# Building the sort's one-hots and the aggregation's masks eight columns at a time in a graph network with experts

### What does this kernel compute?

```python
xl = layernorm(x)
msg = edge_weight[:, None] * xl[src_or_dst_index]          # one row of 256 per edge
aggr = segment_sum(msg, edge_row, num_segments=3125)       # edges 50,000
aggr = aggr + (1.0 + eps) * xl
h = relu(relu(aggr @ W1 + b1) @ W2 + b2)
x = x + normalise(h) * scale + offset
# then: layernorm, top-2 of 8 experts, each a 256 -> 1024 -> 256 block with gelu
```

### Which lines change?

The chunks become 80, 104, 104 and 103 columns, so that every chunk starts at a multiple of eight. VectorE builds one-hots for eight columns in one operation (`sort_batch`), with the column as the innermost dimension, and writes the second payload word of the eight itself; ScalarE writes the first. The masks of eight steps are built by a compare and a multiplication (`sw_batch`) instead of one fused operation a step. Keys, lanes and weights are held in f16 for this. Buffers and leads grow accordingly. The loads of table words no longer check their bounds at run time. The one-hots of the ranking are turned round in the same way. GpSimd fills three constant tables more. The weight conversions of the last chunk stand five steps apart rather than in pairs one step apart.

```diff
-    CH = (79, 104, 104, EC - 287)
+    CH = (80, 104, 104, EC - 288)
     NCH = len(CH)
+    HB = 8
     T0 = [sum(CH[:c]) for c in range(NCH)]
-    SN = [-(-(C + NB - 1) // 4) * 4 for C in CH]
+    SN = [-(-(C + NB - 1) // HB) * HB for C in CH]
     RG = 20
     RING = 32
-    LEAD = 6
-    SWR = 8
+    LEAD = 2 * HB
+    SWB = 3
     LAG = 5
-    SR = 8
+    SR = 2 * HB
     PACK = 4
...
-        epay = f32view(Wall, at, EC * PAY).rearrange("p (c k) -> p c k", k=PAY)
-        e16 = f32view(Wall, at, EC * PAY).bitcast(F16).rearrange("p (c k two) -> p c k two", k=PAY, two=2)
-        at += EC * PAY
-        lo_hot = f32view(Wall, at, SR * P // 2).bitcast(F16).rearrange("p (s n) -> p s n", s=SR)
-        at += SR * P // 2
+        at += at % 2
+        pay = [f32view(Wall, at + k * (EC + 1), EC) for k in range(2)]
+        pay_h = [w.bitcast(F16).rearrange("p (c two) -> p c two", two=2) for w in pay]
+        at += 2 * (EC + 1)
+        lane_h, step_h = (f32view(Wall, at + k * (EC + 1) // 2, (EC + 1) // 2).bitcast(F16) for k in range(2))
+        at += EC + 1
+
+        lo_hot, hi_hot = (f32view(Wall, at + k * SR * P // 2, SR * P // 2).bitcast(F16)
+                          .rearrange("p (s n c) -> p s n c", s=2, c=HB) for k in range(2))
+        at += SR * P
...
+        Sw = RB[:, NT * D - SWF:NT * D].bitcast(F16).rearrange("p (s k n c) -> p s k n c", s=SWB, k=2, c=HB)
+
+        rep = RB[:, NT * D - SWF - TABF - REPF:NT * D - SWF - TABF].bitcast(F16).rearrange("p (n c) -> p n c", c=HB)
...
-        CONV_AT = {8 + (SN[-1] - 10) // 11 * (j // 2) + j % 2: j for j in range(len(CONV))}
+        CONV_AT = {6 + (SN[-1] - 12) // 11 * (j // 2) + 5 * (j % 2): j for j in range(len(CONV))}
...
+            link(pool.iota(iota_i[:, 0:HB * P], [[1, P], [0, HB]], base=P, channel_multiplier=0))
+            link(pool.tensor_copy(rep, iota_i[:, 0:HB * P].rearrange("p (n c) -> p n c", c=HB)))
+            pool.nop().then_inc(const_done, 1)
+            link(pool.tensor_copy(own_rep, own_h.rearrange("p (b a) -> p b a", a=1).to_broadcast([N2, NB, RG])))
+            link(pool.tensor_copy(blk_rep, iota_h[:, 0:NB].rearrange("p (b a) -> p b a", a=1).to_broadcast([P, NB, RG])))
...
             def sort_step(c, k):
                 n, s = T0[c] + k, (T0[c] + k) % SR
-                pe.wait_ge(sort_built, n + 1)
                 pe.wait_ge(words_built, n + 1)
+                if n % HB == 0:
+                    pe.wait_ge(sort_built, n // HB + 1)
                 if c and k == 0:
                     pe.wait_ge(idx_out, c)
                 if k == 0:
...
                            start=True, stop=False, skip_group_check=True)
                 for j in range(PAY):
                     half = lo_word[:, s, j // 2, :].bitcast(F16).rearrange("p (n two) -> p n two", two=2)[:, :, 1 - j % 2]
-                    m = mm(bank[0][:, j * P:j * P + SN[c]], half, hi16[:, s, 0:SN[c]],
+                    m = mm(bank[0][:, j * P:j * P + SN[c]], half, hi_hot[:, n // HB % 2, 0:SN[c], n % HB],
                            start=False, stop=k == CH[c] - 1, skip_group_check=True)
                 m.then_inc(sort_mm, 1)
...
-                    words[h] = pe.value_load(slot_tab[0:1, h:h + 1], min_val=0, max_val=RING ** PACK - 1)
+                    words[h] = nc.s_assert_within(pe.value_load(slot_tab[0:1, h:h + 1]), min_val=0, max_val=RING ** PACK - 1,
+                                                  skip_runtime_bounds_check_because="a word holds PACK slots of the ring")
...
-                mm(o, Sw[:, n % SWR, 0, :], ring[:, bass.ds(at, D)], start=True, stop=False)
-                mm(o, Sw[:, n % SWR, 1, :], ring[:, bass.ds(at, D)], start=False, stop=False)
-                mm(o, Sw[:, n % SWR, 0, :], ring[:, bass.ds(at + D, D)], start=False, stop=True).then_inc(agg_mm, 1)
+                high, low = (Sw[:, n // HB % SWB, k, :, n % HB] for k in range(2))
+                mm(o, high, ring[:, bass.ds(at, D)], start=True, stop=False)
+                mm(o, low, ring[:, bass.ds(at, D)], start=False, stop=False)
+                mm(o, high, ring[:, bass.ds(at + D, D)], start=False, stop=True).then_inc(agg_mm, 1)
...
             def words(n):
 
-                s = n % SR
-                act.wait_ge(hot_built, n + 1)
-                for k in range(2):
-                    last = act.activation(lo_word[:, s, k, :], lo_hot[:, s, :], ACT.Copy, scale=epay[:, n, 2 + k:3 + k])
-                last.then_inc(words_built, 1)
+                act.wait_ge(hot_built, n // HB + 1)
+                act.activation(lo_word[:, n % SR, 0, :], lo_hot[:, n // HB % 2, :, n % HB], ACT.Copy, scale=pay[0][:, n:n + 1]
+                               ).then_inc(words_built, 1)
 
             def sw_low(n):
 
-                act.wait_ge(sw_hi, n + 1)
-                act.activation(Sw[:, n % SWR, 1, :], Sw[:, n % SWR, 0, :], ACT.Copy, scale=rec_r[:, n:n + 1]).then_inc(sw_built, 1)
+                act.wait_ge(sw_hi, n // HB + 1)
+                act.activation(Sw[:, n // HB % SWB, 1, :, n % HB], Sw[:, n // HB % SWB, 0, :, n % HB], ACT.Copy,
+                               scale=rec_r[:, n:n + 1]).then_inc(sw_built, 1)
...
-                dve.tensor_tensor(e_oh[c % 2][:, cols[0]:cols[-1] + 1, :],
-                                  blk_h[:, c0:c0 + n].rearrange("p (t a) -> p t a", a=1).to_broadcast([P, n, NB]),
-                                  iota_h[:, 0:NB].rearrange("p (a b) -> p a b", a=1).to_broadcast([P, n, NB]),
+                number = blk_rep[:, :, 0:n] if c else iota_h[:, 0:NB].rearrange("p (b a) -> p b a", a=1).to_broadcast([P, NB, n])
+                dve.tensor_tensor(e_oh[c % 2][:, :, cols[0]:cols[-1] + 1], number,
+                                  blk_h[:, c0:c0 + n].rearrange("p (a t) -> p a t", a=1).to_broadcast([P, NB, n]),
                                   ALU.is_equal).then_inc(oh_built, 1)
...
-                link(dve.tensor_copy(epay[:, c0:c0 + C, 0], pos_j[:, 0:C]))
+                link(dve.tensor_scalar(lane_h[:, c0:c0 + C], pos_j[:, 0:C], float(P), None, ALU.add))
                 link(dve.tensor_scalar(pos_j[:, 0:C], pos_i[:, 0:C], 7, P - 1, ALU.arith_shift_right, ALU.bitwise_and))
                 link(dve.tensor_scalar(pos_i[:, 0:C], pos_i[:, 0:C], SHIFT, None, ALU.arith_shift_right))
-                link(dve.tensor_tensor(epay[:, c0:c0 + C, 1], pos_j[:, 0:C], pos_i[:, 0:C], ALU.add))
+                link(dve.scalar_tensor_tensor(out=step_h[:, c0:c0 + C], in0=pos_j[:, 0:C], scalar=float(P), in1=pos_i[:, 0:C],
+                                              op0=ALU.add, op1=ALU.add))
...
-            def sort_build(n):
-                s, c = n % SR, max(k for k in range(NCH) if T0[k] <= n)
-                if n >= SR:
-                    dve.wait_ge(sort_mm, n - SR + 1)
-                dve.tensor_scalar(lo_hot[:, s, :], iota_h[:, 0:P], epay[:, n, 0:1], None, ALU.is_equal).then_inc(hot_built, 1)
-                dve.tensor_scalar(hi16[:, s, 0:SN[c]], iota_h[:, 0:SN[c]], epay[:, n, 1:2], None, ALU.is_equal).then_inc(sort_built, 1)
+            def sort_batch(j, w):
+
+                n, s = j * HB, j % 2
+                c = max(k for k in range(NCH) if T0[k] <= n)
+                along = lambda a, rows: a[:, n:n + w].rearrange("p (a c) -> p a c", a=1).to_broadcast([P, rows, w])
+                if j >= 2:
+                    dve.wait_ge(sort_mm, n - HB)
+                dve.tensor_tensor(lo_hot[:, s, :, 0:w], rep[:, :, 0:w], along(lane_h, P), ALU.is_equal).then_inc(hot_built, 1)
+                dve.wait_ge(hot_built, j + 1)
+                dve.tensor_tensor(lo_word[:, n % SR:n % SR + w, 1, :].rearrange("p c n -> p n c"), lo_hot[:, s, :, 0:w],
+                                  along(pay[1], P), ALU.mult)
+                dve.tensor_tensor(hi_hot[:, s, 0:SN[c], 0:w], rep[:, 0:SN[c], 0:w], along(step_h, SN[c]), ALU.is_equal
+                                  ).then_inc(sort_built, 1)
...
-            def sw_high(n):
-                if n >= SWR:
-                    dve.wait_ge(agg_mm, n - SWR + 1)
-                dve.tensor_scalar(Sw[:, n % SWR, 0, :], iota_k[:, :], rec_key[:, n:n + 1], rec_w[:, n:n + 1],
-                                  ALU.is_equal, ALU.mult).then_inc(sw_hi, 1)
+            def sw_batch(j):
+
+                n, s = j * HB, j % SWB
+                along = lambda a: a[:, n:n + HB].rearrange("p (a c) -> p a c", a=1).to_broadcast([P, P, HB])
+                if j >= SWB:
+                    dve.wait_ge(agg_mm, (j - SWB + 1) * HB)
+                link(dve.tensor_tensor(Sw[:, s, 0, :, :], rep, along(rec_key), ALU.is_equal))
+                dve.tensor_tensor(Sw[:, s, 0, :, :], Sw[:, s, 0, :, :], along(rec_w), ALU.mult).then_inc(sw_hi, 1)
 
             def rows_of(n):
 
-                return dve.value_load(blk_tab[0:1, n:n + 1], min_val=0, max_val=NB * D)
+                return nc.s_assert_within(dve.value_load(blk_tab[0:1, n:n + 1]), min_val=0, max_val=NB * D,
```

(94 more changed lines are left out.)

4 lines of the change are left out of this document (1 added, 3 removed).

### What does the profiler show before the change?

One profiled execution on the slowest core, in us unless ns is written; L12 is line 12 of the kernel. 1 busy time (PEld: TensorE's weight loads), 2 busy tenths in 40 slices (PEclk: granted clock), 3 DMA queues, 4 the chain that ended last, 5 costly groups with the idle time before them and its releaser, 6 DMA issues.

```text
span 1292.3 us, 30685 instructions
## 1 busy us (share of the span) xinstructions
PE 961.0 (74%) x8166; PEld 680.5 (53%) x8167; DVE 875.9 (68%) x2733; ACT 661.6 (51%) x2024; POOL 635.6 (49%) x652
## 2 busy tenths in 40 slices
PE   2257767786767776667668686862899999999996
PEld 1134555245542554234446455762677777777774
DVE  6888899789977998666555546667455555555553
ACT  0557888367954997344333243432544444444442
POOL 2680776655777577763666110133444444444442
PEclk9998789568976999775555588875899999999998
DMA  3122332352333233433444012231022222222221
GB/s 120 42 90 76 95 107 83 99 108 64 98 107 107 75 105 106 139 123 113 149 153 141 1 59 74 94 114 49 22 42 41 41 41 41 44 45 40 41 41 22
DMA packets 60042, 101.78 MB, mean 79 GB/s; under 512 B 10829, under 2 KB 43579, under 8 KB 59934
## 3 DMA queue, kind: packets, MB, share of 16 engines
q0 software_dynamic: 29520, 65.96, 21.0%
q1 hardware_dynamic: 30414, 34.53, 8.3%
HBM read 83.24 MB, written 17.22 MB: 78 GB/s over the span
## 4 chain that ended last, share of the span: by engine, by line
PE 47%; DVE 23%; ACT 9%; issue 9%; DVEq 5%; DMA 4%; POOL 2%; POOLq 0%; another core or an unknown queue 0%; ACTq 0%; SPq 0%
PE bank L936 8%; ACT Wall L994 5%; PE bank L923 5%; DVEq L1429 4%; PE bank L779 4%; PE bank L925 4%; PE bank L924 4%; PE bank L792 4%; DVE RA L1436 3%; PE bank L938 3%; DVE RB L1424 3%; ACT RB L1000 3%; PE bank L781 3%; PE bank L780 3%; DVE Wall L1372 2%
## 5 line engine op out<-in xcount | busy, mean ns | idle before, releaser
L620 POOL DMA_INDIRECT Wall<-xl_d,gbuf x391 | 378.5, 968 | 238.4 <-PE bank L781 123.2
L1000 ACT ACTIVATE RB<-RB,gbuf 128x128 f16<-128x128 f16 x488 | 191.9, 394 | 220.7 <-DVE RB L1424 220.3
L779 PE MATMUL bank<-Wall,RB 128*128 x488 | 165.2, 338 | 153.6 <-ACT RB L1000 73.0
L994 ACT ACTIVATE Wall<-Wall 128x128 f32<-128x128 f16 x782 | 252.6, 389 | 43.1 <-DVE Wall L1372 41.5
L1436 DVE TENSOR_TENSOR RA<-RA,bank 128x256 f32 x488 | 201.0, 412 | 69.1 <-PE bank L781 65.3
L1424 DVE TENSOR_SCALAR RB<-RB,gbuf 128x128 f16<-128x128 f16 x488 | 169.0, 347 | 58.4 <-issue 36.1
L779 PEld LDWEIGHTS bank<-Wall,RB 128*128 128x128 f16 x488 | 54.1, 111 | 264.6 <-issue 259.9
L667 POOL DMA_INDIRECT out_dram<-RA,slot_tok x56 | 88.8, 1586 | 199.7 <-DVE RA L1683 192.2
L745 PE MATMUL bank<-Wall 128*128 128x128 f16 (+1 forms) x1564 | 151.5, 240 | 37.2 <-ACT Wall L994 18.2
L1111 ACT ACTIVATE RA<-bank,b1T 128x128 f32<-128x128 f32 x448 | 127.7, 368 | 87.7 <-PE bank L925 86.1
L780 PE MATMUL bank<-Wall,RB 128*128 x488 | 168.4, 345 | 0.0
(11 more groups left out here) (302 smaller groups left out, 1561.4 us busy)
## 6 DMA issues: line engine op xcount, KB each, us to landing
stage<-in_L_ffn_W SPq DMA_DIRECT2D x11, 1024.0 KB, 5.2
Wall<-xl_d,gbuf POOLq DMA_INDIRECT x391
Wall<-in_L_ffn_W SPq DMA_DIRECT2D x5, 1024.0 KB, 5.1
Wall<-in_x SPq DMA_DIRECT2D x4, 640.0 KB, 6.8
xl_d<-Wall SPq DMA_DIRECT2D x4, 640.0 KB
out_dram<-RB SPq DMA_DIRECT2D x4, 640.0 KB
xn_d<-RA SPq DMA_DIRECT2D x4, 640.0 KB
RB<-in_x SPq DMA_DIRECT2D x1, 2304.0 KB, 12.6
```

The source lines that it names most:

```text
L620: pool.indirect_dma_start(out=ring[:, t % RING * 2 * D:(t % RING + 1) * 2 * D], out_offset=None, in_=xl_d, in_offset=bass.IndirectOffsetOn ...
L779: mm(o, Sw[:, n % SWR, 0, :], ring[:, bass.ds(at, D)], start=True, stop=False)
L994: last = act.activation(lo_word[:, s, k, :], lo_hot[:, s, :], ACT.Copy, scale=epay[:, n, 2 + k:3 + k])
L1000: act.activation(Sw[:, n % SWR, 1, :], Sw[:, n % SWR, 0, :], ACT.Copy, scale=rec_r[:, n:n + 1]).then_inc(sw_built, 1)
```

### How fast was the old version?

| | before |
|---|---|
| time, median of 3 runs (lowest, highest) | 1290.93 us (1289.52, 1292.53) |
| profiled execution: its own time; its span | 1294.02 us; 1292.3 us |
| busy share of PE, DVE, ACT, POOL | 74%, 68%, 51%, 49% |
| chain that ended last: PE, DVE, ACT, issue, DVEq | 47%, 23%, 9%, 9%, 5% |
| of it DVEq at line 1429 (`rows_of`) | 4% |
| gathers (L620 POOL), 391 | 378.5 us busy, 968 ns each |
| word writes (L994 ACT), 782 | 252.6 us busy, 389 ns each |
| one-hots (L1372 and L1373 DVE), 391 each | 109.4 and 109.0 us busy |

### Did it help?

Change in run time: +11.0%.

The changed kernel took 1442.06 us, the median of ten runs (1424.79 to 1448.29), against 1292.73 us for the kernel before, also over ten (1289.52 to 1294.86). By the medians it is 149 us slower. Executions over 1.5% above the fastest of their kernel, four of the changed kernel's twelve, are left out of the comparison, which leaves about 1435 us, 142 us slower, and a ratio of 1.1102 with a 95% interval of 1.1064 to 1.114. The profiled execution took 1435.12 us; its span went from 1292.3 to 1433.4 us.

A forecast was written before the change was run, and what follows sets the result against it. The prediction took VectorE, ScalarE close behind, to bound sorting stretches, gathers the rest, and VectorE's queue the last chunk. Savings of 20 us beside sorts, 5 in the first sort and 15 in the last chunk, 40 us, gave 1251 us, range 1212 to 1288.

The forecast's parts named there:

- the prediction's first: While a sort runs beside the aggregation, VectorE sets the pace, ScalarE close behind; elsewhere the gathers set it.
- the way to the other side: Slower case: full-rate f16 batches, strided operands slowing TensorE, adds held back; 0.1 us more for 312 columns, 1320 us; slower 0.13.
- VectorE's gain: Columns sorted beside the aggregation: batches save 0.1 us for some 300 columns, 30 us, of which 20 stay after the gather's pace.
- perhaps 0.1 after overlap: VectorE's recorded saving of 0.36 us per column and step was expected to be worth perhaps 0.1 us after overlap.
- Four of the five operations: VectorE's batches per eight columns and steps: four expected at about half the 1.4 us rate, near 0.7 us.
- the fifth: VectorE's batch that writes the f32 words, expected to take all 1.4 us.
- The price of the slow rate: VectorE batch of up to 1,024 elements priced at 1.4 us, from a 500-element f16 row with repeated innermost operand, 726 ns.
- ScalarE's relief: One of two 389 ns word writes per column goes, 391 times, 152 us of records; first chunk's sort gains 5 us.
- checks and conversions together: Last chunk: checks gone from VectorE's queue and conversions spread out, 128 steps at 0.12 us, 15 us.
- the end of the aggregation: The change acts from the first sort to the end of the aggregation, put at about 725 us.

### Why was the prediction wrong?

**The main cause.** The change interleaves eight f16 columns so that VectorE can build them together. TensorE then streams the sort's one-hot with neighbouring elements 16 bytes apart, and a product of 128 columns takes 0.229 us for 0.058. There are 1,564 such products: 1,564 x 0.171 = 267 us of TensorE's time, of which idle time took up part. With that one operand's elements next to each other again and all else as changed, the kernel took 1322.2 us, where the changed one took 1442.1 by the median of ten runs, and 1435.1 in its profiled execution. With nothing changed in the kernel before but that operand, 16 bytes apart, it took 1451.5 to 1475.8 us instead of 1293.

**The step that failed** is the prediction's first: that VectorE, with ScalarE close behind, sets the pace while a sort runs. That fitted the kernel before, where VectorE was busy 365 us of the three sorting chunks' 425, TensorE 303 and ScalarE 308, and I carried it over to the kernel after without pricing what the layout does to the readers. I named strided operands slowing TensorE as part of the way to the other side, but gave the whole of it 0.1 us a column and 1320 us; TensorE alone pays 4 x 0.171 = 0.68 us a column. Its old pace, 0.33 us for a step's three products and 0.23 for a column's four, had left 29% of those chunks idle; the new one, 0.92 us for a column, filled it. In the sorting chunks TensorE went from 303 busy us in 425 to 529 in 575, and the chain of waits from 3.6% on the sort's products to 48.1%.

**VectorE's gain: right by the records, nothing in busy time.** The prediction had the batches save 0.36 us a column and step by their recorded lengths, "perhaps 0.1 after overlap". Four of the five operations were forecast near 0.7 us and took 0.69 (one 0.735); the fifth, which writes the f32 words, was forecast at 1.4 and took 2.0. But VectorE was busy 366 us in the sorting chunks of the changed kernel for 365 before. The small operations had overlapped: a compare of 0.25 us started its successor after 0.163. The whole of the saving, from 483 to 388 us of records, was overlap that had cost nothing. The price of the slow rate was read a little low as well, 726 ns for 500 elements being 1.49 us for 1,024 and not 1.4; batches with an operand repeated innermost measured 1.2. The Trainium skill, "VectorE: DVE Perf Modes", in What auto-detection actually checks, says that a mode of twice the pace needs all tensors 16-bit with a step of one; the trace agrees: 1,024 elements in 690 ns, and 1,225 when one operand is repeated along the innermost dimension.

ScalarE's relief didn't come either. The prediction took 152 us of word writes off it; in the sorting chunks it was busy 327 us for 308, since its operations on single interleaved columns take 532 to 951 ns for 389 to 394.

**What is left with TensorE's operand mended.** The sorting chunks took 151, 169 and 158 us, against 134, 153 and 138 before, and against 121, 148 and 132 in the kernel before without its checks, which is the fair measure, as the change leaves out the checks too. It is shared: VectorE was busy 383 us there, and ScalarE's mask halves had 15.6% of the chain of waits for 6.7% before. Giving ScalarE back the second of a column's two payload words cost 16 us more and filled it in some windows to 60 of 60 us. Laying the elements of the aggregation's masks next to each other as well relieved ScalarE, 388 ns for 950, but cost VectorE 65 us, and the kernel 46. How much bursts of building add to this was not separated.

**The rule behind the slow product.** The Trainium skill, "SBUF — State Buffer", in Specifications (TRN2), says that the memory is read in 16-byte cachelines, that at least two hits on a line are wanted for full bandwidth, and that each crossing to a new line pays a penalty. The runs fit a price by lines: 0.229 us at one element a line, 0.118 at two, 0.058 at eight. They would fit one by distance as well, which was not tried apart. They disagree that two hits are enough: at two, this product still took twice its time, and the kernel 10 us more (1302.99 us). The measurement decides: 1.8 ns for each line at one or two elements a line.

**The clock.** The slow operand also came with a slower TensorE around it. From 205 to 300 us the aggregation's products of 256 columns took a median of 417 ns and started 213 ns apart, the pace of 1.2 GHz, though TensorE was busy 95 of 95 us and the granted clock there reads 1.00; why the two disagree isn't shown. Beside a sort in the kernel before, from 183 to 221 us, they took 273 ns and started 109 apart. Over all steps 71% ran at the slow pace, for 49% before, 82% in the 1473.5 us execution of the kernel before with the one-line layout, and 52% with the operand laid together. By these numbers that is some 107 steps more at 3 x 0.104 us, an estimate of 33 us of TensorE's time that came with the operand and mostly went with it. The slow sort products themselves took 0.23 us at either pace, so the clock isn't what made them slow.

**The checks and the last chunk: right in kind, too small, and put in the wrong place.** The prediction had 15 us for checks and conversions together, in the last chunk alone. Taking the checks out of the kernel before, and nothing else, gave 1249.99 us, 42.5 less: 213 ns a step fall away in VectorE's sequencer, and checks on TensorE's loads with them, whose share isn't known. 15.5 us of the gain lie in the last chunk and 23.6 in the three sorting ones, where the chain of waits had 8.6% of 425 us on VectorE's table load, 36 us. The profile before gave that line 4% of the whole span, some 50 us, and the prediction charged it to the last chunk only. That chunk ends at 756 us, not at the 725 that it gives for the end of the aggregation. The changed kernel's last chunk gained 34 us; the 19 that the checks don't explain are open: the masks come in batches and further ahead, the conversions stand apart, and VectorE was busy 98 us there for 117, and none of these was tried alone. So the forecast of 1251 us is, by chance, the time of the kernel before with its checks left out and nothing else.

### What carries over to other kernels?

A layout that makes one engine's batch cheap is paid for by each engine that takes a single column out of it: look at how far apart the elements of a streamed matmul operand lie before pricing the batch. Price the readers of a changed layout, on engines with idle time too: a quarter of the pace on 1,564 small products turned an engine 71% busy into the limit. Price small operations from start to start, not by their records: 95 us less of records on VectorE were no busy time less. And look through a sequencer's own instructions: leaving out the bounds checks of table loads, 213 ns a step on VectorE, was worth 3.3% by itself.

### What did the runs show of the hardware?

- A product streaming 128 f16 columns: 0.058 us with elements adjacent, 0.118 us 8 bytes apart, 0.229 us 16 bytes apart, start to start at the median, and the last within 3 ns of that while 256-column products around it took 272 or 417 ns.
- The loaded operand minds it less: the mask as weights 16 bytes apart took a median of 146 to 164 ns to load for 98 to 102, and at the faster pace the aggregation's products still started 0.11 to 0.13 us apart (0.11 to 0.12 before).
- ScalarE, 128 f16 elements read and written 16 bytes apart: 951 ns for 394; read only that way, written f32 adjacent: 532 for 389.
- VectorE's records of small operations overlap: compares of 0.25 us for 128 f16 elements started a median of 0.163 us apart in a row.
- VectorE, 128 f16 elements written 16 bytes apart: 519 ns for 280; 8 bytes apart 387. A batch written as f32 to eight separate rows took 2.0 us for 1,024 elements.
- GpSimd's gather issue took 1,097 ns in the changed kernel for 968, and 967 in the kernel without checks; with the masks laid together 1,153. What lengthens it was not isolated.
